# A four-layer graph network: one array in DRAM is cleared at another time, and layer 0's norms and turns run further ahead

## The diff under test

The 24 clears of `dst_rows` are no longer issued in one go, before the loads of the layer's vectors; two or three of them are issued ahead of each turn of the loop that stores `zs` and `ys`. The norm of a tile is written over the tile in `xs` and no longer into the ring `he`, which now holds only `zs`. Norms run four tiles ahead of the products and turns three; a turned tile has one of four buffers where it had one of two.

```diff
+        hs_turned = [part.rearrange("p (k n) -> p k n", k=KT)
+                     for part in (tiles[:, 0], tiles[:, 1], tiles[:, 2], g[:, NT * DH:NT * DH + D])]
...
+        TURNED = 3
...
-        for t in range(NT + 1):
-            act_jobs += ([("hsT", t)] if t < NT else []) + ([("zs", t - 1)] if t else [])
+        act_jobs += [("hsT", t) for t in range(TURNED)]
+        for t in range(NT):
+            act_jobs += ([("hsT", t + TURNED)] if t + TURNED < NT else []) + [("zs", t)]
...
# SyncE
-            for k in range(DST_ZEROS):
-                sp.dma_start(dz[:, k * dst_zeros:(k + 1) * dst_zeros], zeros[:, 0:dst_zeros]).then_inc(zeroed, 16)
+
+            def clear_dst_rows(pieces):
+                for k in pieces:
+                    sp.dma_start(dz[:, k * dst_zeros:(k + 1) * dst_zeros], zeros[:, 0:dst_zeros]).then_inc(zeroed, 16)
+
...
             for t in range(1, NT + 2):
+                clear_dst_rows(range(DST_ZEROS * (t - 1) // (NT + 1), DST_ZEROS * t // (NT + 1)))
                 if t <= NT:
                     sp.wait_ge(act_read, A[("zs", t - 1)] + 1)
                     sp.dma_start(z_dram[:, (t - 1) * D:t * D], he[:, (t - 1) % 4]).then_inc(he_stored[(t - 1) % 4], 16)
...
# ScalarE
             act.wait_ge(wt_stored[0], 32)
+            for t in range(2, TURNED + 1):
+                root(("he", t), one_rstd[:])
+            for t in range(TURNED):
+                copy_job(("hsT", t), flat(hs_turned[t]))
             for t in range(NT):
-                if t >= 2:
-                    act.wait_ge(for_dve, V[("ys", t - 2)] + 1)
-                copy_job(("hsT", t), flat(hT[:, t % 2]))
-                if t + 2 < NT:
-                    root(("he", t + 2), one_rstd[:])
-                if t:
-                    copy_job(("zs", t - 1), he[:, (t - 1) % 4])
-            copy_job(("zs", NT - 1), he[:, (NT - 1) % 4])
+                if t + TURNED + 1 < NT:
+                    root(("he", t + TURNED + 1), one_rstd[:])
+                if t + TURNED < NT:
+                    copy_job(("hsT", t + TURNED), flat(hs_turned[(t + TURNED) % 4]))
+                if t >= 4:
+                    act.wait_ge(he_stored[t % 4], 16 * (t // 4))
+                copy_job(("zs", t), he[:, t % 4])
...
# TensorE
-            pe.wait_ge(he_ready, 1)
-            turn_tile(("hsT", 0), he[:, 0])
+            def turn_hs(t):
+                pe.wait_ge(he_ready, t + 1)
+                turn_tile(("hsT", t), xs[:, t])
+
+            for t in range(TURNED):
+                turn_hs(t)
             for t in range(NT):
-                if t + 1 < NT:
-                    pe.wait_ge(he_ready, t + 2)
-                    turn_tile(("hsT", t + 1), he[:, (t + 1) % 4])
+                if t + TURNED < NT:
+                    turn_hs(t + TURNED)
                 pe.wait_ge(act_read, A[("hsT", t)] + 1)
-                linear(("ys", t), [(hT[:, t % 2], ws[:, 1])], D)
-                linear(("zs", t), [(hT[:, t % 2], ws[:, 0])], D)
+                linear(("ys", t), [(hs_turned[t % 4], ws[:, 1])], D)
+                linear(("zs", t), [(hs_turned[t % 4], ws[:, 0])], D)
...
# VectorE
             def norm0(t):
-                if t >= 4:
-                    dve.wait_ge(he_stored[t % 4], 16 * (t // 4))
-                    dve.wait_ge(for_act, A[("hsT", t - 4)] + 1)
                 dve.wait_ge(xe_loaded[t], 16)
-                layernorm(("he", t), he[:, t % 4], xs[:, t])
-                vts(he[:, t % 4], he[:, t % 4], 0.0, None, ALU.max).then_inc(he_ready, 1)
+                layernorm(("he", t), xs[:, t], xs[:, t])
+                vts(xs[:, t], xs[:, t], 0.0, None, ALU.max).then_inc(he_ready, 1)
...
+            for t in range(2, TURNED + 1):
+                norm0(t)
             for t in range(NT):
-                if t + 2 < NT:
-                    norm0(t + 2)
+                if t + TURNED + 1 < NT:
+                    norm0(t + TURNED + 1)
```

## The program it belongs to

```python
edge_index = jnp.stack([src, dst])
deg = jnp.maximum(jax.ops.segment_sum(jnp.ones(dst.shape, jnp.float32), dst, num_segments=1250), 1.0)
h = jnp.maximum(_layernorm(x, axis=-1), 0.0)
x = x + _L0_gnn_ref(h, src, dst, deg, ...)
...
def _L0_gnn_ref(x, edge_src, edge_dst, deg, W_self, W_neigh, bias, gamma, beta):
    h_self = jnp.einsum('nd,od->no', x, W_self)
    neigh_sum = jax.ops.segment_sum(x[edge_src], edge_dst, num_segments=n)
    neigh_mean = neigh_sum / jnp.maximum(deg, 1.0)[:, None]
    h_neigh = jnp.einsum('nd,od->no', neigh_mean, W_neigh)
    h = h_self + h_neigh + bias
    mu = jnp.mean(h, axis=-1, keepdims=True)
    var = jnp.mean(jnp.square(h - mu), axis=-1, keepdims=True)
    h = (h - mu) * jax.lax.rsqrt(var + LN_EPS)
    return h * gamma + beta
```

## Where the time went without the edit

| | before |
|---|---|
| median of 3 runs, us | 1330.11 (1328.53 to 1330.36) |
| the profiled execution, us | 1331.89 |
| its span, us | 1330.1 |
| PE, DVE, ACT, POOL busy share | 88%, 78%, 46%, 54% |
| clears of `dst_rows`: DMAs, KB each, first and last start | 24, 511.5, 90.4 us and 114.0 us |
| DMA share and GB/s in 100:110, 110:120, 120:130 us | 1.04, 384; 1.04, 385; 1.04, 341 |
| DMA share and GB/s in 180:190, 200:210, 220:230, 250:260 us | 0.03, 2; 0.18, 56; 0.25, 84; 0.18, 56 |
| layer 0's linear products on PE | 179.85 to 260.7 us |
| last scatter of the cells starts; `cell_rows` is loaded; first chunk weighted on POOL | 272.83; 274.99; 279.79 us |
| DMA to landing of a cell scatter, min, median, max | 2.1, 2.1, 8.5 us |

### Its profile

How to read it: one execution, slowest core, us unless ns; L and a number is a source line. 1 busy time by engine, 2 the same in 40 slices (tenths; PEclk the granted TensorE clock), 3 DMA queues, 4 the chain that set the end, 5 groups by cost and what they waited for, 6 DMA issues and landing times.

```text
span 1330.1 us, 20369 instructions
## 1 busy us (share of the span) xinstructions
PE 1169.4 (88%) x4264; PEld 735.3 (55%) x4264; DVE 1043.0 (78%) x2245; ACT 615.2 (46%) x1513; POOL 724.6 (54%) x834
## 2 busy tenths in 40 slices
PE   4446989759899999899988599999999899998998
PEld 3233444324444445458776355555555688886787
DVE  8999556659999998757375599999999998888533
ACT  5121111147777720332152388888888733334211
POOL 5775777768888834677677466666666000000000
PEclk9676989969999999999999799999999999998999
DMA  6749322230000046334235877777777100002231
GB/s 213 242 144 355 133 75 65 89 118 27 20 18 28 10 170 210 112 99 137 83 89 155 259 234 228 233 240 224 243 235 218 31 1 1 1 1 94 77 99 38
DMA packets 89963, 167.90 MB, mean 126 GB/s; under 512 B 16396, under 2 KB 44942, under 8 KB 88116
## 3 DMA queue, kind: packets, MB, share of 16 engines
q1 hardware_dynamic: 60740, 99.81, 23.3%
q0 software_dynamic: 25440, 59.96, 14.5%
q10 hardware_dynamic: 3728, 7.47, 1.7%
HBM read 115.96 MB, written 51.23 MB: 126 GB/s over the span
## 4 chain that ended last, share of the span: by engine, by line
PE 58%; POOL 12%; issue 9%; DVE 8%; DMA 8%; DVEq 2%; ACT 1%; POOLq 0%; SPq 0%; ACTq 0%
PE pb L1539 10%; POOL cell_rows L787 9%; PE pb L1399 6%; PE pb L1364 6%; PE pb L1634 5%; DMA cell_rows<-tiles,gidx 4%; PE pb L1607 4%; PE pb L1609 4%; PE pb L1608 4%; PE pb L1553 3%; PE pb L1555 2%; PE pb L1556 2%; DMA arena<-p_rows,arena 2%; PE pb L1450 2%; PE pb L1469 2%
## 5 line engine op out<-in xcount | busy, mean ns | idle before, releaser
L837 POOL DMA_INDIRECT dst_rows<-ering,gidx x168 | 175.5, 1045 | 99.6 <-issue 71.6
L787 POOL DMA_INDIRECT cell_rows<-tiles,gidx x167 | 175.9, 1054 | 53.8 <-issue 42.5
L1539 PE MATMUL pb<-arena 128*128 128x512 f32 x368 | 190.5, 601 | 3.6 <-ACT arena L1111 3.6
L891 POOL DMA_INDIRECT arena<-p_rows,arena x96 | 99.5, 1036 | 60.0 <-issue 25.8
L2166 DVE TENSOR_TENSOR arena<-pb,arena 128x512 f32<-128x512 f32 x184 | 122.3, 684 | 9.3 <-DMA arena<-p_rows,arena 7.7
L955 ACT ACTIVATE arena<-iota,free 128x128 f32<-128x128 f32 x266 | 92.2, 394 | 64.7 <-PE pb L1364 40.2
L891 POOL DMA_INDIRECT arena<-p_rows,ws x88 | 92.6, 1052 | 45.7 <-issue 24.3
L1364 PE MATMUL pb<-arena 128*128 128x384 f32 x268 | 97.1, 504 | 20.4 <-POOL arena L844 20.3
L1555 PE MATMUL pb<-high,low 128*128 128x512 f32 x138 | 107.5, 779 | 3.1 <-DVE arena L2181 2.4
L1364 PE MATMUL pb<-tiles,arena 128*128 128x384 f32 x264 | 95.1, 503 | 15.0 <-DVE arena L1964 10.0
L1962 DVE TENSOR_TENSOR arena<-pb,arena 128x192 f32 x266 | 94.0, 353 | 13.3 <-PE pb L1364 12.8
(11 more groups left out here) (368 smaller groups left out, 2710.4 us busy)
## 6 DMA issues: line engine op xcount, KB each, us to landing
dst_rows<-ering SPq DMA_DIRECT2D x24, 511.5 KB, 16.0
ering<-in_edge_attr_dram SPq DMA_DIRECT2D x41, 256.0 KB, 3.0
arena<-adj SPq DMA_DIRECT2D x10, 640.0 KB, 4.0
arena<-dst_rows SPq DMA_DIRECT2D x24, 264.0 KB, 4.3
arena<-wt_gru SPq DMA_DIRECT2D x48, 128.0 KB, 4.1
ws<-dst_rows SPq DMA_DIRECT2D x22, 264.0 KB, 4.4
arena<-in_x_dram SPq DMA_DIRECT2D x18, 256.0 KB, 8.0
arena<-in_L_gnn_W_hh_dram SPq DMA_DIRECT2D x3, 1024.0 KB, 9.2
```

Source lines behind the costliest of these rows:

```text
L787: nc.gpsimd.indirect_dma_start(cell_rows[:, :], bass.IndirectOffsetOnAxis(gidx[:, SPAN * a + k:SPAN * a + k + 1], 0), cring[:, a, k], None ...
L837: nc.gpsimd.indirect_dma_start(dst_rows[:, :], bass.IndirectOffsetOnAxis(gidx[:, k:k + 1], 0), ering[:, k, :], None).then_inc(e_scattered[ ...
L891: nc.gpsimd.indirect_dma_start(rows[:, k % GROUP, :], None, p_rows[:, :], bass.IndirectOffsetOnAxis(edge_rows(k).bitcast(I32)[:, 0, DE:DE ...
L1539: nc.tensor.matmul(e_bank(k)[:], erowT[:, k % 4], w1e_sb, start=True, stop=True).then_inc(edge_mm, 1)
```

## A guess before measuring

GpSimd's cell scatters were taken to bound the kernel up to 279.8 us, then the blocks. Scatters land some 6 us earlier (8.3 removed, about 2 added), VectorE caps this: 1330.1 - 5.1 = 1325.0 us, range 1321.0 to 1330.0.

## Timing with the edit

Change in run time: -0.41%.

| | before | with the change |
|---|---|---|
| median, us | 1330.28 (1328.53 to 1334.17, 7 runs) | 1324.53 (1321.28 to 1330.07, 7 runs) |
| ratio, 95% interval | | 0.9959 (0.9939 to 0.9979) |
| span of the profiled execution, us | 1330.1 | 1328.3 |
| last cell scatter starts, us | 272.83 | 265.52 |
| layer 0's products on PE, us | 179.85 to 260.7 | 187.61 to 261.3 |

A ratio compares runs of the two kernels, with its 95% interval; it is near the quotient of the two medians, but not equal to it. A second chip gave the changed kernel 1326.30 us against 1332.80 us, ratio 0.9946 (0.9931 to 0.9961). The change is worth 0.4 to 0.5%. The profiled execution of the changed kernel was the longest of its seven (1330.07 us), so its whole span understates the gain; the stretch up to 480 us is read here, where it isn't unusual.

What follows compares the result with a forecast made beforehand.

Steps and rivals of the forecast that it cites:

- The stalls removed: GpSimd's waits for unlanded scatters beside the clears, 7.8 us plus some 0.5 us of restarts, go away: 8.3 us.
- The stalls added: Eleven bursts of 1 to 1.5 MB beside the products cost GpSimd's scatters 0 to 0.4 us each, about 2 in all.
- The products: On TensorE in layer 0, gaps close but the first starts near 185.4 us, not 179.85; they end again near 261 us.
- The cap: VectorE's clear of the arena, behind the last ys store and three clears, starts near 269.5 us; blocks 5 to 5.5 earlier.
- other side: Each burst stops GpSimd about 1 us, the last scatter waits behind the clears: 1334 us; slower by over 0.2%: 0.10.
- The rest moves with them: Everything behind the start of the blocks, itself 5 to 5.5 us earlier, moves along: 1330.1 - 5.1 = 1325.0 us.

## Afterwards

### Why the prediction was right, and where its sizes were off

The forecast was 1325.0 us (1321.0 to 1330.0) from 1330.1; measured were 1324.53 us from 1330.28, ratio 0.9959 (0.9939 to 0.9979). On a second chip the changed kernel took 1326.30 us against 1332.80 us.

**The main cause** of the measured gain is that GpSimd no longer stands still. Before, 12.3 MB of clears filled the DMA engines from 100 to 130 us (share 1.04), and three refills of the scatters' buffers waited 1.44, 2.31 and 4.04 us for scatters that hadn't landed. With the change these waits are gone and the last scatter starts at 265.52 us instead of 272.83. With the clears moved alone, norms and turns left as they were, the kernel took 1325.69 us against 1333.38 us before on the same chip, ratio 0.9948 (0.9930 to 0.9966): the whole gain, as finely as the intervals tell. With norms and turns ahead alone it took 1331.86 us, ratio 0.9996 (0.9982 to 1.0011): no gain that is shown. With all 24 clears in one go beside the products the waits came back there (1.12, 3.40 and 1.77 us), the last scatter started at 273.0 us, and the kernel took 1333.95 us. So what counts is how much is queued at once, and it is the pieces that make the new place good.

**Luck has a part in how close the centre came.** 1325.0 us is 0.5 us from the median, while the interval of the ratio spans gains of 2.8 to 8.1 us. In the profiled pair the blocks started less early than forecast, and the stretch behind them gave about as much more.

The Trainium skill, "DMA: Bandwidth & Descriptors", section "Queues, rings and completion order", says that each DMA engine takes turns between the queue rows that have work for it, a packet at a time. The traces agree in this much: a scatter on GpSimd's queue still landed beside a full SyncE queue, but 6.8 us after its issue at the median (8.5 at most) from 95 to 135 us, where 2.1 us is the usual time.

**The stalls removed**, forecast at 8.3 us, measured 8.0: that is the lead at the refill of GpSimd's buffer behind the load of x (174.51 us before, 166.51 after, and 166.51 again on the second chip). In the four other traces without clears at 90 us it was 8.8 to 9.4 us, so a microsecond of it varies with the execution.

**The stalls added** by eleven bursts beside the products, forecast at about 2 us, came out at half of that in the changed kernel and not in every variant. From that refill to the last one GpSimd took 93.6 us in both kernels with no clears there, 94.7 and 94.3 us with the change (two chips), 95.2 and 95.6 us with the clears on ten turns of the loop instead of eleven, and 96.9 us with the clears moved alone. So bursts of 1.0 to 1.5 MB cost 0.7 to 3.3 us in all. In the changed kernel a piece landed 4.2 us after its issue at the median, against the buffers' slack of three columns, 3.8 us.

**The products**: "they gain nothing" held, but the first starts at 187.61 us and not near 185.4. The forecast added two more norms of 2.6 us to the old start, 179.85 us (which makes 185.1), and put at nothing the work on the edges' places that VectorE does between the second norm and the third, 2.1 us (179.14 to 181.23 us). Before, it ran beside the first product; now the first product waits for it, too. The gaps between tiles closed, and the end is at 261.3 us, forecast 261.

**The cap** was named rightly, VectorE's clear of the arena behind the last store of ys; its size was off by 1.5 us: the clear starts at 270.95 us (forecast 269.5), VectorE is in the blocks at 274.81 (forecast 273.3). The term that was too small is the three clears ahead of that store, counted at 3.9 us. From the issue of the store of ys before the last to VectorE's clear it takes 8.6 us with the change (262.34 to 270.95), 8.7 us on the second chip and 8.6 us with the clears moved alone; with no clear between the two stores it took 3.9 us before (261.73 to 265.64) and 3.8 to 4.3 us in the four other traces. So against the kernel before they cost 4.7 us, and the products end 0.6 us later. How the 4.7 us fall on issue and landing varies: SyncE took 2.46 us to issue the three and the store landed 4.4 us after its own issue ended, on the second chip 1.45 and 5.9 us. So the start of the blocks gained 3.9 us on VectorE and 4.5 us on TensorE, not 5 to 5.5; on the second chip VectorE began them at 274.05 us and TensorE at 275.74 us, 0.8 us sooner.

The last scatter starts 7.3 us earlier, but the load of the cells, which waits for it, is issued only 5.2 us earlier (269.76 against 274.99 us). This part of the forecast's other side, a last scatter held up beside the clears, came true; it cost nothing, as ScalarE has the cells at 273.32 us, before VectorE is ready.

The same section of the Trainium skill has it that within a queue each DMA engine takes its descriptors in the order of the ring. That agrees with a store that lands later behind 1.5 MB of clears. The last scatter, which is on another queue, was late there too: the load that waits for it was issued 3.3 us after the scatter had been issued by GpSimd, where it had been 1.2 us before the change.

**"The rest moves with them"** was right to about a microsecond or two and can't be had finer: from the start of the blocks on TensorE to layer 0's first sum the gain grew from 4.5 to 5.4 us in the profiled pair, and over the whole kernel it is 5.75 us on one chip and 6.5 us on the other. How a lead is lost again was seen where the blocks began still earlier. The kernel with no clear ahead of the last ys led the changed one by 2.6 us at the blocks and by 0.1 us at layer 1's sums, and took 1325.50 us against 1326.30 us, which the intervals don't separate.

**The other side**, 1 us lost in each of eleven bursts, did not come: with the change refills beside the products wait 0.26 us at most, with the clears moved alone 0.59 us, and with the clears on ten turns 0.63 us.

### What to carry to other kernels

A large write that nobody needs soon is not free because it runs on the DMA engines: look for the engine that waits for its own small DMAs beside it, and count the time between its refills. Put such a write where the DMA share is low, and in pieces whose time is near the slack of that engine's buffers (here 1.0 to 1.5 MB against 3.8 us; no other size was tried); the same bytes in one go cost 10 us there. Then look at the last piece: whatever stands behind it on the queue, and is waited for at the end of the stage, is the new limit.

### What the runs showed of the hardware

TensorE's granted clock can fall behind a wait of only 2.00 us: four matmuls of 128x256 took 1.74 us there and the next four 1.91 us, where the same groups behind the same wait took 1.10 and 1.03 us in another kernel's execution. The granted clock was 0.50 in the first case, the lower of its two levels (1.2 of 2.4 GHz), and 1.00 in the second; from 570 us to the wait TensorE had done the same work at 1.00 in both. It fell there in three of eight traces. A lead of a microsecond or two at the start of a stage can be lost so, with nothing wrong in the order of the work.

Twelve megabytes of clears beside GpSimd's scatters cost them little as long as they come in pieces: with a DMA share of 0.54 instead of 0.22 from 175 to 265 us GpSimd lost 0.7 to 1.0 us in the changed kernel, and up to 3.3 us in a variant. In one go the same bytes cost it 10 us.

Three DMAs of 511.5 KB ahead of a 256 KB store on the same queue made it land 4.7 to 4.8 us later than in the kernel before, in three traces alike, however the time fell on issue and landing.
